# One run per partition in HBM for the modulation matrix and the attention weights of an AdaLN block

## The diff under test

Before, the modulation matrix (512 x 3072) and the attention weights (512 x 512) lie in HBM row by row as given, and a transfer reads four separate runs of 2 KB for a partition (two for a half); in the modulation matrix, neighbouring rows are 12 KB apart. After, the host stores them in the order (part, partition, tile of rows, column), so that a partition's share of one 512x512 part is one run of 8 KB, and of a half one run of 4 KB. The number, order, bytes and destinations of the transfers are the same, as is all compute.

```diff
             def load_wmod(n):
-                sp.dma_start(wmod_st[n][:, :, :], wmod[:, n * F:(n + 1) * F].rearrange("(k p) n -> p k n", p=P))\
-                    .then_inc(wmod_loaded[n], 16)
+                sp.dma_start(wmod_st[n][:, :, :], wmod[n, :, :, :]).then_inc(wmod_loaded[n], 16)
 
             def load_mod_halves(n):
-                view = wmod[:, n * F:(n + 1) * F].rearrange("(k p) n -> p k n", p=P)
                 for i in range(2):
                     ks = slice(i * KT // 2, (i + 1) * KT // 2)
-                    sp.dma_start(wmod_st[n][:, ks, :], view[:, ks, :]).then_inc(mod_half_loaded[n][i], 16)
+                    sp.dma_start(wmod_st[n][:, ks, :], wmod[n, :, ks, :]).then_inc(mod_half_loaded[n][i], 16)
 
             def load_w(n):
-                view = (w_q, w_k, w_v, w_o)[n].rearrange("(k p) n -> p k n", p=P)
+                view = (w_q, w_k, w_v, w_o)[n]
                 for i in range(2):
...
+    def rows_in(w, kinds):
+
+        return np.asarray(w).reshape(KT, P, kinds, F).transpose(2, 1, 0, 3)
+
...
-        "wmod": L0_wmod,
-        "w_q": L0_attn_Wq, "w_k": L0_attn_Wk, "w_v": L0_attn_Wv, "w_o": L0_attn_Wo,
+        "wmod": rows_in(L0_wmod, KINDS),
+        "w_q": rows_in(L0_attn_Wq, 1)[0], "w_k": rows_in(L0_attn_Wk, 1)[0],
+        "w_v": rows_in(L0_attn_Wv, 1)[0], "w_o": rows_in(L0_attn_Wo, 1)[0],
```

## The computation

```python
# L0_c (8, 512), L0_wmod (512, 6*512), x (8, 512, 512), attention weights (512, 512)
mod = (_silu(L0_c) @ L0_wmod).reshape(8, 6, 1, -1)
sa, ca, ga, sb, cb, gb = (mod[:, i] for i in range(6))
ga = (2 * (ga >= 0) - 1) * jnp.maximum(jnp.abs(ga), 0.25)
gb = (2 * (gb >= 0) - 1) * jnp.maximum(jnp.abs(gb), 0.25)
h = _layernorm(x) * (1 + ca) + sa
x = x + ga * attention(h, Wq, bq, Wk, bk, Wv, bv, Wo, bo)     # 8 heads of 64
h = _layernorm(x) * (1 + cb) + sb
x = x + gb * ffn(h, wq_gate, s_gate, wq_up, s_up, wq_down, s_down)   # int weights, hidden 1408
```

## Baseline

| what | us |
|---|---|
| measured time, median of 3 (207.09 to 207.41) | 207.3 |
| span of the profiled execution, slowest core | 206.2 |
| spans of the 8 cores in it | 202.4 to 206.2 |
| TensorE busy | 185.3 (90%) |
| VectorE busy | 139.1 (67%) |
| ScalarE busy | 119.8 (58%) |
| GpSimd busy | 84.1 (41%) |

### Its profile

One profiled execution on the slowest core, in us unless ns is written; L12 is line 12 of the kernel. 1 busy time (PEld: TensorE's weight loads), 2 busy tenths in 40 slices (PEclk: granted clock), 3 DMA queues, 4 the chain that ended last, 5 costly groups with the idle time before them and its releaser, 6 DMA issues.

```text
span 206.2 us, 2784 instructions; the slowest of 8 cores (202.4 to 206.2 us)
## 1 busy us (share of the span) xinstructions
PE 185.3 (90%) x994; PEld 154.0 (75%) x994; DVE 139.1 (67%) x251; ACT 119.8 (58%) x222; POOL 84.1 (41%) x83
## 2 busy tenths in 40 slices
PE   6939879999999999899999949999999999999940
PEld 6929768888887887567576836889998788889920
DVE  1688598869789866799788445788634444345590
ACT  3000869872269589999996951666577565424200
POOL 5149624396063988579697931121100000000050
PEclk9975999999999999999999985999999999999995
DMA  3999999340682699999980000000000000000014
GB/s 75 276 336 295 313 335 298 116 105 2 159 254 96 155 195 267 239 310 321 311 293 2 3 0 0 3 0 0 3 0 2 0 3 0 0 0 0 3 65 148
DMA packets 10898, 25.68 MB, mean 125 GB/s; under 512 B 1280, under 2 KB 1280, under 8 KB 10880
## 3 DMA queue, kind: packets, MB, share of 16 engines
q1 hardware_dynamic: 10880, 25.45, 42.0%
HBM read 20.47 MB, written 1.05 MB: 104 GB/s over the span
## 4 chain that ended last, share of the span: by engine, by line
PE 56%; DVE 16%; ACT 15%; issue 4%; DMA 4%; SPq 1%; POOL 1%; DVEq 0%; ACTq 0%
PE banks L803 11%; PE banks L502 10%; PE banks L578 5%; PE banks L552 5%; ACT square_out L948 4%; DMA wmod_stage<-wmod 4%; PE banks L597 3%; PE banks L822 3%; PE banks L828 3%; PE banks L538 3%; PE banks L539 2%; ACT pr L910 2%; ACT w_ff L955 2%; PE banks L561 2%; PE banks L512 2%
## 5 line engine op out<-in xcount | busy, mean ns | idle before, releaser
L1528 POOL TENSOR_TENSOR pr<-pr,rinv 128x512 f32<-128x512 f32 x30 | 32.1, 1092 | 19.6 <-DVE rinv L1197 19.3
L803 PE MATMUL banks<-h_lo,w_ff 128*128 128x256 f32 (+1 forms) x136 | 26.2, 315 | 0.4 <-DVE h_lo L1403 0.4
L803 PE MATMUL banks<-h_hi,w_ff 128*128 128x256 f32 (+1 forms) x136 | 26.2, 315 | 0.1
L910 ACT ACTIVATE pr<-banks,negmax 128x512 f32<-128x512 f32 x32 | 22.0, 696 | 3.4 <-DVE negmax L1192 3.2
L1201 DVE TENSOR_TENSOR pt_lo<-banks,pt_hi 128x512 fp32r<-128x512 f32 x32 | 20.9, 684 | 4.3 <-ACT pt_hi L916 4.3
L1638 POOL TENSOR_TENSOR xr<-xr,t 128x512 f32<-128x512 f32 x2 | 2.6, 1333 | 51.8 <-DVE t L1440 51.8
L803 PEld LDWEIGHTS banks<-h_hi,w_ff 128*128 128x128 f32 x136 | 21.0, 190 | 2.8 <-issue 0.5
L803 PEld LDWEIGHTS banks<-h_lo,w_ff 128*128 128x128 f32 x136 | 20.7, 190 | 2.2 <-DVE h_lo L1403 0.6
L916 ACT ACTIVATE pt_hi<-banks 128x512 fp32r<-128x512 f32 x32 | 18.8, 607 | 5.0 <-PE banks L552 5.0
L1449 DVE SCALAR_TENSOR_TENSOR a_sb<-tanh_sb,banks 128x256 f32<-128x256 f32 (+1 forms) x17 | 8.5, 499 | 18.3 <-ACT tanh_sb L1070 17.8
L552 PEld LDWEIGHTS banks<-ident,pr 128*128 128x128 f32 x128 | 14.3, 140 | 6.9 <-DVE pt_lo L1201 5.1
(11 more groups left out here) (151 smaller groups left out, 408.6 us busy)
## 6 DMA issues: line engine op xcount, KB each, us to landing
w_raw<-w_ffn SPq DMA_DIRECT2D x11, 768.0 KB, 10.8
wmod_stage<-wmod SPq DMA_DIRECT2D x4, 1024.0 KB, 15.5
wmod_stage<-wmod SPq DMA_DIRECT2D x4, 512.0 KB, 9.4
kt<-k_hi SPq DMA_DIRECT2D x12, 128.0 KB, 2.4
xr<-x SPq DMA_DIRECT2D x4, 256.0 KB, 4.9
wq_stage<-w_q SPq DMA_DIRECT2D x2, 512.0 KB, 12.4
wk_stage<-w_k SPq DMA_DIRECT2D x2, 512.0 KB, 15.0
wv_stage<-w_v SPq DMA_DIRECT2D x2, 512.0 KB, 14.1
```

The source lines that it names most:

```text
L803: mm = pe.matmul(bank, lhs, (h2_lo if part == 1 else h2_hi)[:, k, t0:t1], start=(n == 0), stop=(n == KT * parts - 1))
L910: act.activation(pr[:, h % 2, st, :], SC[st], ACT.Exp, bias=negmax[:, h % 2, st:st + 1], scale=1.0, accum_out=ssum[:, h % 2, st:st + 1]).t ...
L1528: pool.tensor_tensor(row_, row_, rinv[:, h % 2, st:st + 1].to_broadcast([P, S]), ALU.mult)\
```

## Timing with the edit

About level: a run takes 0.32% more time than it did.

| what | before | after |
|---|---|---|
| measured time, median of 10 runs each | 207.3 | 208.19 |
| ratio after to before, 95% interval | | 1.0032 (1.0018 to 1.0047) |
| span of the profiled execution, slowest core | 206.2 | 206.9 (time of that execution 208.64) |
| spans of the 8 cores in it | 202.4 to 206.2 | 202.8 to 206.9 |

The account below looks back on a forecast made before the run. The prediction took TensorE's matmuls as the bound from 27 us, and before that a chain through the shift matrix's first half. Its sum was 207.3 - 0.7 = 206.6 us, range 204.8 to 207.8.

Parts of the forecast that it names:

- from 27 us on the chain of waits is almost only TensorE's matmuls: Whole kernel: TensorE bounds it from 27 us; before that the chain waits 7.77 us for the shift matrix's first half.
- longer runs buy little in the bulk: Bulk transfers: 2 KB runs already moved 311 to 315 GB/s at 14 to 22 us, against 318 with 6 KB runs.
- the slow stretch from 7 to 9.4 us: Shift matrix's first strided half in flight: 225 GB/s, 98% of engines' time taken; 318 GB/s supposed with longer runs.
- The term itself, 0.7 us: Shift matrix's first half: its 0.52 MB would take 1.65 us instead of 2.33, 0.7 us less.
- the 1.80 us wait: VectorE, variance ready at 9.11 us, idles 1.80 us for the shift matrix's first half; the 0.7 us saving fits inside.
- the attention weights don't matter: Later weight loads: claimed to give nothing, their waits being hidden behind compute.
- The stated way to the other side: Early loads: uneven engine finishes or harder core collisions delay the first half, the clock dip grows: 208.2 us; slower 0.17.

## Review

### Why the prediction was wrong

The forecast was 206.6 us, 0.7 us faster; measured were 208.19 us against 207.3, a ratio of 1.0032 (1.0018 to 1.0047).

**The main cause.** The new layout let some cores read ahead and left others behind, and it did so by its pitch, the distance in HBM from one partition's piece to the next. A matrix of 512x512 was stored as 128 pieces of 8 KB, one for each partition, but most of the early loads read it in halves: 4 KB out of every 8 KB. With that pitch the rates of the cores parted or fell: 147 to 416 GB/s from 7 to 9 us, where the kernel before had 212 to 253 on every core, and 180 to 416 from 17 to 20 us; and with only the attention weights laid out that way, 139 to 162 GB/s on all eight cores from 17 to 20 us, where it had 255 to 306. With both layouts kept but 1 KB of padding behind each piece and runs just as long, no core was below 246 GB/s in the first stretch or 302 in the second; with each half stored as one block, none below 264 or 299.

What the parting does to the time: on four of the eight cores the first product of the shift matrix started at 11.04 to 12.15 us (before: 10.71 to 11.38 on all), and the time is that of the slowest core. In the three profiles with the modulation matrix in the new layout, the 13 cores whose first product began at 11.04 us or later had spans of 205.6 us on average and the other 11 had 203.9; the slowest core was each time one of the 13. The kernel before had 204.6 on average. Modulation matrix alone in the new layout: 1.0030 (1.0014 to 1.0046). Attention weights alone: 1.0044 (1.0025 to 1.0064). The two costs do not add up; both together gave 1.0032. That the pitch spoils the rates is shown; that the whole of the 0.3% goes with it is shown less firmly, since with padded pieces the ratio was 1.0013 (0.9982 to 1.0044) and with blocks 1.0014 (0.9986 to 1.0042), which leaves room for either.

**That from 27 us on the chain of waits is almost only TensorE's matmuls, and ahead of it runs through the first half of the shift matrix.** The second part held: the same transfer stands at the head of the slowest core's chain after, 9.00 us long instead of 7.77. The first part was read too widely. It is so to about 70 us; the whole chain of the kernel before has

```profile
PE 56%; DVE 16%; ACT 15%; issue 4%; DMA 4%; SPq 1%; POOL 1%; DVEq 0%; ACTq 0%
```

and in the kernel with only the attention weights laid out anew it ran through a late modulation part and what VectorE or ScalarE made of it well behind 27 us (TensorE took it over at 57.4 us on one core, at 38.9 on the slowest).

**That longer runs buy little in the bulk.** This held, as far as it goes: from 20 to 30 us the kernel before moved 324 to 335 GB/s and the one with long runs and padding 332 to 345, some 3% more, while rows padded one by one, in runs of 2 KB, moved 306 to 325.

**That the slow stretch from 7 to 9.4 us, 225 GB/s, came from short, strided runs and would go at 318.** This is the step that failed. The rate of the slow stretch was compared with that of another stretch in which whole, gapless pieces were read; that the new layout has the halves read 4 KB out of every 8 KB was not seen. The term itself, 0.7 us, was about right as a mean over the cores and wrong for the slowest. In the changed kernel the first half landed at 10.16 us on average instead of 10.88, but at 8.98 to 9.20 on four cores and at 10.94 to 12.05 on the other four (before: 10.60 to 11.28). With padded pieces it landed on all cores at 10.15 to 10.54 us, 0.5 earlier on average, with blocks at 9.47 to 10.59, 0.7 earlier. The reason given was only in part the right one: with rows padded one by one, runs still of 2 KB, the half landed 0.3 us earlier and the rate from 7 to 9 us was 269 to 323 GB/s. So the place of the rows counted, not only the length of the runs; each of these is one profile.

**That the gain, fitting into the 1.80 us wait, would reach the end.** This failed too. With long runs and padding the half landed earlier on all cores and the time was 1.0013 (0.9982 to 1.0044) of before; with blocks it was 1.0014 (0.9986 to 1.0042). Neither interval holds the 0.997 that 0.7 us would be. Some of the gain seems to be lost to the clock. After the gap that begins at about 11 us, TensorE was granted 1.2 GHz for 3.4 to 10.2 us on the cores of the kernel before, and first projections start anywhere between 22.2 and 25.7 us, though the first halves landed within 0.7 us. Among cores with stretches of the same length the gain is still there: at 6.8 us first projections began at 23.03 us on average before (five cores) and at 22.70 with padded pieces (five), at 10.2 us at 25.64 (two) and 24.76 (three). But padding left three cores with the longer stretch, and before there were two. A few tenths of a microsecond drown in that. (The mean clocks of the cores before were 0.953 to 0.985; the prediction has 0.954 as the lowest.) In the bad direction it adds: of 32 profiled cores with the 8 KB pitch (the changed kernel twice, and either part alone) seven were held at 1.2 GHz for 13.7 us, of 32 without it (the kernel before and the three others) none. Six of the seven are among the 13 cores whose first product was late. That count is no proof that the late landings caused it: the seventh had its first half on time, with the weights alone, and so had two of eight cores when the changed kernel held its further loads back.

**That the attention weights don't matter, their waits being hidden.** This failed, in the direction that was not asked about: nothing could be gained there, but something lost. With them alone in the new layout, the last of Wv landed at 29.3 to 30.3 us instead of 25.8 to 26.4, ScalarE waited 0.9 to 2.2 us for it on every core, and the modulation parts queued behind it came some 3 us late: on two cores one held VectorE and with it the softmax, on the slowest core one held ScalarE and with it the keys.

**The stated way to the other side** was a harder collision of the eight cores on the contiguous matrix, a later first half and a longer stretch at the low clock, at 208.2 us. That is what the slowest profiled core shows, with a half that landed at 12.05 us and a clock of 0.50 until 27 us. That its number, for which no sum was given, was met so closely is luck. The contiguous place alone isn't what does it, either: read without gaps, with each half one block, the same matrix showed no parting of the cores.

**What in the HBM does it** is open. From 7 to 9 us the parting goes by neighbours, for the most part: of the twelve pairs of cores (0 and 1, 2 and 3, and so on) profiled with the modulation matrix in the new layout, eleven had one core at 370 to 416 GB/s from 7 to 9 us and the other at 147 to 236, sums of 517 to 651, and one pair had 163 and 177. From 17 to 20 us it didn't: in the changed kernel cores 0, 1, 4 and 5 moved 382 to 416 GB/s and cores 2, 3, 6 and 7 moved 180 to 242, so that both cores of a pair were fast or both slow. When each core issued its further loads only after its first half had landed, no first product began later than 10.31 us, so the traffic behind the half is needed for the harm. The Trainium skill's page "HBM Reference" says under Specifications (TRN2) that the two cores of a pair share the bandwidth of one stack, about 716 GB/s. The traces agree only in part: the sums from 7 to 9 us stay below that, but from 17 to 20 us cores 0 and 1 of the changed kernel moved 382 and 416 GB/s, 798 together if their starts lie close. The part that the pitch plays has a likeness in the Trainium skill's page "DMA: Bandwidth & Descriptors": under Latency and other measured facts it tells that row pitches of large powers of two, 512 KiB and more, lower the rate of copies, that a few KiB of padding bring it back, and that aliasing of HBM channels is an inference; the runs here show something like it at a pitch of 8 KB (139 to 162 GB/s from 17 to 20 us with the attention weights so stored), and with 1 KB of padding in all the matrices it is gone (302 to 352). Nor is a core simply bound to half the rate at that pitch, as the four cores at 382 to 416 GB/s show.

### What to carry to other kernels

Lay weights out for the transfers that read them: if a matrix is loaded in halves, store each half as one block, or pad the pieces, so that no transfer takes 4 KB out of every 8 KB as here. Neither made this kernel measurably faster than before; they brought the rates back. With all eight cores drawing at once, look at the rates and landings of every core in the same short stretch before and after, as the slowest core sets the time and its mean rate hides that the others got ahead. And before a shorter early wait is counted as gain, see how far the starts behind it already scatter from core to core.

### What the runs showed of the hardware that was not expected

- Runs of 2 KB in the queue were hardly a handicap: 324 to 335 GB/s from 20 to 30 us on all cores of the kernel before, against 332 to 345 with runs of 4 and 8 KB and padding.
- A pitch of 8 KB with 4 KB read of each, in the attention weights alone, brought all eight cores to 139 to 162 GB/s for 3 us; with 1 KB of padding for each piece, there and in the modulation matrix, they moved 302 to 352.
- The stretch at 1.2 GHz after TensorE's first gap had very different lengths with the same instructions in the same order: 3.4 to 10.2 us on the cores of the kernel before, 3.4 to 13.7 us in two profiles of the changed kernel.
